# A graph attention layer: permuted score keys, one scratch write per graph, and a reordered cycle

**Profile.** How to read it: one execution, slowest core, us unless ns; L and a number is a source line. 1 busy time by engine, 2 the same in 40 slices (tenths; PEclk the granted TensorE clock), 3 DMA queues, 4 the chain that set the end, 5 groups by cost and what they waited for, 6 DMA issues and landing times.

```text
span 800.8 us, 19668 instructions
## 1 busy us (share of the span) xinstructions
PE 703.6 (88%) x5820; PEld 607.9 (76%) x5820; DVE 468.9 (59%) x2147; ACT 516.7 (65%) x1560; POOL 455.3 (57%) x508
## 2 busy tenths in 40 slices
PE   4747499898989989898998989899998989899898
PEld 4536479687877968687886978778796878779697
DVE  5563756557575665757565665747566575756430
ACT  3442777666676857667686766767676666768533
POOL 2340765564756556575665557566555657565643
PEclk9957699999999999999999999999999999999999
DMA  8035342716344371724436172542528163341700
GB/s 252 5 98 155 93 146 69 224 43 196 96 112 137 84 207 43 213 78 134 133 80 192 44 234 56 157 131 74 178 56 235 43 189 102 106 143 39 211 27 27
DMA packets 86546, 96.99 MB, mean 121 GB/s; under 512 B 18432, under 2 KB 78080, under 8 KB 86528
## 3 DMA queue, kind: packets, MB, share of 16 engines
q1 hardware_dynamic: 83440, 96.63, 41.1%
q10 hardware_dynamic: 3088, 0.14, 0.3%
HBM read 54.80 MB, written 41.94 MB: 121 GB/s over the span
## 4 chain that ended last, share of the span: by engine, by line
PE 50%; DMA 14%; DVE 13%; ACT 13%; issue 5%; SPq 3%; POOL 1%; DVEq 0%; ACTq 0%; POOLq 0%
PE ps L296 37%; DMA pT<-blocks_dram 13%; ACT prob L569 9%; DVE prob L736 5%; PE ps L367 5%; DVE prob_blocks L753 4%; SPq L209 3%; PE ps L354 2%; ACT L569 2%; PE ps L303 2%; ACT kT L557 1%; DMA g2c<-in_L_gnn_ln_g 1%; PE ps L402 1%; DVE row_min L736 1%; PE ps L400 1%
## 5 line engine op out<-in xcount | busy, mean ns | idle before, releaser
L569 ACT ACTIVATE prob<-prob,row_min 128x128 f32<-128x128 f32 x512 | 197.9, 392 | 5.6 <-DVE row_min L736 5.4
L994 POOL TENSOR_TENSOR h_lo<-prob,h_hi 128x512 fp32r<-128x512 f32 x128 | 161.8, 1298 | 66.6 <-ACT h_hi L587 65.9
L983 POOL TENSOR_TENSOR prob<-prob,inv_sum 128x512 f32<-128x512 f32 x128 | 131.9, 1042 | 111.2 <-DVE inv_sum L744 109.0
L400 PE MATMUL ps<-w_hi,h_hi 128*128 128x256 f32 x512 | 147.1, 287 | 0.0
L402 PE MATMUL ps<-w_hi,h_lo 128*128 128x256 f32 x512 | 144.2, 282 | 0.1
L401 PE MATMUL ps<-w_lo,h_hi 128*128 128x256 f32 x512 | 144.0, 281 | 0.0
L736 DVE CUSTOM_DVE_ANT_0 prob<-ps,mask 128x128 f32<-128x128 f32 x512 | 112.1, 284 | 37.7 <-PE ps L354 35.0
L296 PE MATMUL ps<-x2T_hi,w_hi 128*128 128x512 f32 x256 | 115.1, 450 | 9.7 <-ACT x2T_hi L551 7.8
L575 ACT CAST oT_hi<-ps 128x256 fp32r<-128x256 f32 x64 | 23.9, 373 | 129.0 <-PE ps L367 129.0
L296 PE MATMUL ps<-x2T_hi,w_lo 128*128 128x512 f32 x256 | 105.5, 412 | 0.0
L582 ACT ACTIVATE prob<-ps,ff_bias 128x512 f32<-128x512 f32 x128 | 88.3, 690 | 16.5 <-PE ps L296 15.9
(11 more groups left out here) (85 smaller groups left out, 1432.4 us busy)
## 6 DMA issues: line engine op xcount, KB each, us to landing
blocks_dram<-prob_blocks SPq DMA_DIRECT2D x256, 128.0 KB, 2.4
pT<-blocks_dram SPq DMA_DIRECT2D x64, 512.0 KB, 4.6
x_in<-in_x SPq DMA_DIRECT2D x16, 512.0 KB, 3.7
x_res<-in_x SPq DMA_DIRECT2D x32, 256.0 KB, 3.2
out<-y_out SPq DMA_DIRECT2D x64, 128.0 KB, 3.6
pT<-in_L_gnn_W SPq DMA_DIRECT2D x2, 1024.0 KB, 10.1
adj_in<-in_adj SPq DMA_DIRECT2D x16, 64.0 KB, 3.3
stage_a<-in_L_gnn_Wq SPq DMA_DIRECT2D x1, 256.0 KB, 5.5
```

The source lines that it names most:

```text
L400: pe.matmul(ps[:, bank, 0:H], h_hi[:, f, rows], w2_hi[:, f, :], start=(f == 0), stop=False)
L569: last = act.activation(prob[:, j, h, :], prob[:, j, h, :], ACT.Exp, bias=row_min[:, j, h:h + 1], scale=-1.0, accum_out=row_sum[:, j, h:h ...
L983: nc.gpsimd.tensor_tensor(prob[:, j, hs, :], prob[:, j, hs, :], inv_sum[:, j, hs].unsqueeze(2).broadcast_to([P, R, S]), ALU.mult).then_inc ...
L994: nc.gpsimd.tensor_tensor(h_lo[:, f, :], h_f32[:, f, :], h_hi[:, f, :], ALU.subtract).then_inc(h_lo_ok, 1)
```

**Timings so far.**

| what | value |
|---|---|
| median of 3 runs | 802.16 us (798.62 to 802.59) |
| the profiled execution | 802.67 us, its span 800.8 us |
| granted TensorE clock, mean | 0.955 of full speed |
| busy: TensorE, ScalarE, VectorE, GpSimd | 703.6, 516.7, 468.9, 455.3 us |
| the chain that ended last, by engine | TensorE 50%, DMA 14%, VectorE 13%, ScalarE 13% |
| of it, the transfer `pT<-blocks_dram` | 13% |

**Computes.**

```python
nx = _layernorm(x, ln1_g, ln1_b)
q = (nx @ Wq + bq).reshape(B, S, HEADS, HEAD_DIM)      # k and v alike
scores = jnp.einsum('bqhd,bkhd->bhqk', q, k) / np.sqrt(HEAD_DIM)
scores = jnp.where(adj_mask[:, None, :, :], scores, NEG)
attn = jax.nn.softmax(scores, axis=-1)
out = jnp.einsum('bhqk,bkhd->bqhd', attn, v).reshape(B, S, H)
x = x + out @ Wo + bo
nx = _layernorm(x, ln2_g, ln2_b)
return x + jax.nn.gelu(nx @ W1 + b1, approximate=False) @ W2 + b2
```

**Patch.** The scores' product writes its keys in another order (position b*32+k holds key 4k+b), and the mask is built in that order. A graph's blocks are then written to the scratch by one transfer of 4 KB for each partition, where four transfers stood, and read back in pieces of 1 KB, where pieces of 4 KB stood. The list of SyncE has each graph's read right behind its write. On TensorE four up products (one before) stand ahead of the first `attend`, and the last one comes after two of the q and k products of the next group. The lists of ScalarE, VectorE and GpSimd are reordered to match: the activation tables are loaded by an instruction of their own ahead of the work that uses them, the copy of `x2T` stands ahead of the last exponentials, `x2_hat_b` and the low part of `x2T` stand within the softmax, and the last block transpose of a group falls into the next cycle. The first and last cycles and their PSUM banks follow suit.

```diff
@@ -205,20 +213,18 @@
             def send_blocks(j, blocks):
 
                 hold_for(sp, blocks_ok, blocks, sp_passed)
-                for a in range(R):
-                    sp.dma_start(blocks_dram[j, :, :, a, :].rearrange("b k f -> k b f"),
-                                 prob_blocks[a * D:(a + 1) * D, j % 2, :, :, :].rearrange("k b h q -> k b (h q)")
-                                 ).then_inc(blocks_out[j], 16)
+                sp.dma_start(blocks_dram[j].rearrange("a k b f -> (a k) (b f)"),
+                             prob_blocks[:, j % 2, :, :, :].rearrange("p b h q -> p (b h q)")).then_inc(blocks_out[j], 16)
 
             def fetch_probs(i, j, attended):
 
-                hold_for(sp, blocks_out[j], i * 64 + 64, sp_passed)
+                hold_for(sp, blocks_out[j], i * 16 + 16, sp_passed)
                 wait(sp, pe_pv, attended)
                 if isinstance(i, int) and i == 0:
                     wait(sp, ff_lo_ok, KC + 2)
                     wait(sp, ff_mm, 1)
-                sp.dma_start(pT[:, j, :, :, :].rearrange("p a h q -> p (a h q)"),
-                             blocks_dram[j].rearrange("b k a f -> (b k) (a f)")).then_inc(pT_in[j], 16)
+                sp.dma_start(pT[:, j, :, :, :].rearrange("p a h q -> p a (h q)"),
+                             blocks_dram[j].rearrange("a k b f -> (k b) a f")).then_inc(pT_in[j], 16)
...
@@ -235,46 +241,37 @@
             load_weight(stage_c[:, :, :], W2, wc_in)
             load_x_res(0, 0, 0)
             load_x_res(0, 1, 2)
-            load_group(1, G)
+            load_x(1, G)
+            load_adj(1, G)
             send_blocks(0, 1)
             for j in range(G):
                 if j < 3:
                     send_blocks(j + 1, j + 2)
                 fetch_probs(0, j, j - G + 1)
+            load_x(2, 2 * G)
             load_x_res(1, 0, G)
-            load_group(2, 2 * G)
+            load_adj(2, 2 * G)
             load_x_res(1, 1, G + 2)
-            send_blocks(0, G + 1)
             for j in range(G):
-                if j < 3:
-                    send_blocks(j + 1, G + j + 2)
+                send_blocks(j, G + j + 1)
                 fetch_probs(1, j, j + 1)
             with sp.Fori(1, NG - 2) as i:
                 two_ahead = sp.snap(i * G + 2 * G)
                 ahead = [sp.snap(i * G + G + 2 * pair) for pair in range(2)]
                 behind = [sp.snap(i * G - G + j) for j in range(G)]
+                load_x(i + 2, two_ahead)
                 load_x_res(i + 1, 0, ahead[0])
-                load_group(i + 2, two_ahead)
+                load_adj(i + 2, two_ahead)
                 load_x_res(i + 1, 1, ahead[1])
-                send_blocks(0, i * G + G + 1)
-                send_blocks(1, i * G + G + 2)
-                fetch_probs(i + 1, 0, i * G + 1)
-                store(i - 1, 0, behind[0])
-                send_blocks(2, i * G + G + 3)
-                fetch_probs(i + 1, 1, i * G + 2)
-                store(i - 1, 1, behind[1])
-                send_blocks(3, i * G + G + 4)
-                fetch_probs(i + 1, 2, i * G + 3)
-                fetch_probs(i + 1, 3, i * G + 4)
-                store(i - 1, 2, behind[2])
-                store(i - 1, 3, behind[3])
+                for j in range(G):
+                    send_blocks(j, i * G + G + j + 1)
+                    fetch_probs(i + 1, j, i * G + j + 1)
+                    store(i - 1, j, behind[j])
             last = NG - 1
             load_x_res(last, 0, last * G)
...
@@ -351,8 +348,8 @@
                         for r in range(R):
                             part = slice(r * D, (r + 1) * D)
                             at = (j % 2) * KC * P + c * P
-                            last = pe.matmul(ps[:, SCORES + r, at:at + P], qT[part, c, rows], kT[part, c, rows],
-                                             start=True, stop=True)
+                            last = pe.matmul(ps[:, SCORES + r, at:at + P].rearrange("p (b k) -> p k b", b=R), qT[part, c, rows],
+                                             kT[part, c, rows], start=True, stop=True)
                 last.then_inc(pe_score, 1)
 
             def attend(i, j):
...
@@ -443,33 +440,31 @@
                 last.then_inc(bias_mm, 1)
 
             def up_and_attend(i, m, with_next):
-                mlp_up(m, 0)
+                for f in range(4):
+                    mlp_up(m, f)
                 wait(pe, y_ok, Y_START + m * G - 1)
                 attend(i, 0)
-                mlp_up(m, 1)
-                mlp_up(m, 2)
+                mlp_up(m, 4)
+                mlp_up(m, 5)
                 wait(pe, y_ok, Y_START + m * G)
                 project(i, 0)
                 attend(i, 1)
-                mlp_up(m, 3)
-                mlp_up(m, 4)
+                mlp_up(m, 6)
+                if with_next:
+                    transpose_x(i + 1)
+                mlp_up(m, 7)
                 project(i, 1)
                 attend(i, 2)
-                mlp_up(m, 5)
-                if with_next:
-                    transpose_x(i + 1)
-                mlp_up(m, 6)
-                project(i, 2)
-                attend(i, 3)
-                mlp_up(m, 7)
 
             def cycle(i):
                 m = i - 1
                 wait(pe, max_ok, i * G * KC + G * KC)
                 up_and_attend(i, m, True)
-                q_k(i + 1, m, (0,))
+                q_k(i + 1, m, (0, 1))
+                project(i, 2)
+                attend(i, 3)
+                q_k(i + 1, m, (2, 3))
                 project(i, 3)
-                q_k(i + 1, m, (1, 2, 3))
                 values(i + 1, (0,))
                 wait(pe, h_ok, m * FC + FC)
...
@@ -504,13 +499,15 @@
                 i, m = NG - 1, NG - 2
                 wait(pe, max_ok, i * G * KC + G * KC)
                 up_and_attend(i, m, False)
+                mlp_down(m, 0, LAST_DOWN_BANKS)
+                project(i, 2)
+                attend(i, 3)
+                mlp_down(m, 1, LAST_DOWN_BANKS)
                 project(i, 3)
-                mlp_down(m, 0)
-                wait(pe, x2_ok, i * G + G)
-                mlp_down(m, 1)
-                mlp_down(m, 2)
+                mlp_down(m, 2, LAST_DOWN_BANKS)
+                wait(pe, y_ok, Y_START + m * G + 2)
                 mlp_transpose(i)
-                mlp_down(m, 3)
+                mlp_down(m, 3, LAST_DOWN_BANKS)
                 for f in range(FC):
                     if f < 4:
...
@@ -586,7 +583,11 @@
                 wait(act, h_ok, m * FC + (f + 1))
                 act.copy(h_hi[:, f, :], h_f32[:, f, :]).then_inc(h_hi_ok, 1)
 
+            def load_table(function):
+                act.activation(table_out[:, :], table_in[:, :], function)
+
             def softmax(i):
+                load_table(ACT.Exp)
                 value(i, 0)
                 value(i, 1)
                 exps(i, 0, 0)
@@ -594,40 +595,42 @@
                 exps(i, 0, 1)
                 exps(i, 1, 0)
                 exps(i, 1, 1)
-                for j in (2, 3):
-                    for c in range(KC):
-                        exps(i, j, c)
-
-            def hidden(i, m, with_next):
+                exps(i, 2, 0)
+                exps(i, 2, 1)
+                exps(i, 3, 0)
+                if not (isinstance(i, int) and i == 0):
+                    copy_T(i - 1, x2T_hi, X2T, pe_x2T, x2T_hi_ok)
+                exps(i, 3, 1)
+
+            def hidden(i, m):
+                load_table(ACT.Gelu)
+                for f in range(3):
+                    gelu(m, f)
+                    hidden_hi(m, f)
+                gelu(m, 3)
                 attn_hi(i, 0)
-                gelu(m, 0)
-                hidden_hi(m, 0)
-                gelu(m, 1)
-                hidden_hi(m, 1)
-                attn_hi(i, 1)
-                gelu(m, 2)
-                hidden_hi(m, 2)
-                gelu(m, 3)
                 hidden_hi(m, 3)
-                attn_hi(i, 2)
                 gelu(m, 4)
                 hidden_hi(m, 4)
                 gelu(m, 5)
-                if with_next:
-                    copy_T(i + 1, xT_hi, XT, pe_xT, xT_hi_ok)
+                attn_hi(i, 1)
                 hidden_hi(m, 5)
                 gelu(m, 6)
-                attn_hi(i, 3)
+
+            def cycle(i):
+                m = i - 1
+                hidden(i, m)
+                copy_T(i + 1, xT_hi, XT, pe_xT, xT_hi_ok)
                 hidden_hi(m, 6)
                 gelu(m, 7)
+                attn_hi(i, 2)
                 hidden_hi(m, 7)
-
-            def cycle(i):
-                hidden(i, i - 1, True)
-                for b in range(2 * KC):
-                    q_k(i + 1, b)
+                q_k(i + 1, 0)
+                q_k(i + 1, 1)
+                attn_hi(i, 3)
+                q_k(i + 1, 2)
+                q_k(i + 1, 3)
                 softmax(i + 1)
-                copy_T(i, x2T_hi, X2T, pe_x2T, x2T_hi_ok)
 
             def first_cycle():
                 copy_T(1, xT_hi, XT, pe_xT, xT_hi_ok)
...
```

(147 more changed lines are left out.)

**Outcome.** Run time went down by 7.3%.

The changed kernel takes 743.44 us (742.31 to 744.39), the kernel before, timed beside it, 802.38 us (798.62 to 802.71). The ratio is 0.927, with a 95% interval of 0.9242 to 0.9299. Its profiled execution has a span of 741.8 us, 59.0 us less than the 800.8 us of before, at a mean granted clock of 0.968 of full speed, where it was 0.955.

What follows compares the result with a forecast made beforehand. The prediction took the round of a group's softmax, not TensorE's work, as the bound. 3.2 us less in each of 14 cycles (45 us) plus 5 us from the first and last: 802 less 50, 752 us, between 738 and 774.

Steps and rivals of the forecast that it cites:

- What bounds the kernel: In the loop, a group's softmax round sets the 46.10 us cycle, not TensorE, which has 3.0 to 4.4 us of slack.
- The cover: Ahead of the first attention, three more up products give 4.7 us more work, against a longest wait of 2.2 us.
- the allowance for the smaller pieces of the read: Probabilities' read from the scratch: should smaller pieces make its 3.8 us become 6, the up products still cover it.
- The first read behind the second write: On the old lists, the first graph's read starts at 418.74, only after the second graph's write; the new lists end this.
- The write: Blocks' transfer to the scratch: three writes per graph less are issued; no size given.
- The size of a cycle: Loop cycles of 42.9 us at a clock near 0.97, 3.2 us less in each of 14 cycles, 45 us.
- The ends: The first and last cycles have the same waits and should give 5 us more.
- The way to the other side: Scores' permuted PSUM write four times as long: 7 us a cycle, 112 us over 16 groups, 864 us; slower given 0.05.

**Why the prediction was right, and where its sizes were off.**

The forecast was 752 us with a range of 738 to 774; 743.44 us was measured.

**The main cause.** Before, the loop's cycle of 46.1 us was set by one group's round: scores, softmax, scratch, attention, the next group's products. TensorE stood idle for 4.4 us of it (46.10 less 41.71 us busy, at full clock), nearly all of it waiting for the probabilities to come back. After, four up products, about 5.8 us of work, stand ahead of the first attention instead of one, the read has landed when it is needed, and the cycle is TensorE's own 41.5 us of work plus 0.3 us. The waits for the reads fell from 43.0 us in all to 1.0 us. The new lists of the four compute engines alone, with the old layout and SyncE's old list, took 745.20 us and so gave 56 of the 59 us. The half of these lists up to the last attention, which has the four up products, took 754.20 us and gave 47 us by itself, with the first read issued as late as ever, 18.0 us after the scores. The four up products without the other moves of that half were not run, so that their own share is argued from these times and not measured.

**What bounds the kernel.** The forecast read two neighbouring cycles of the same 46.10 us at clocks of 0.96 and 1.00, and took from it that TensorE did not set the time. That was right, and a run showed it directly: with SyncE's list alone changed the clock was 1.00 in twelve cycles on end, and each took 46.3 us.

**The cover.** The forecast set 4.7 us of further up products against a longest wait of 2.2 us in one cycle. Measured, the three took 4.4 us (three quarters of 5.84 us), and the longest wait of the run was 2.6 us. This step held. So did the allowance for the smaller pieces of the read: the forecast let it grow from 3.8 to 6 us, and its median went from 4.6 to 4.2 us.

**The first read behind the second write.** The forecast named this as part of the fault. It is true of the lists, but with SyncE's list alone changed the kernel was slower, 808.76 us: each read stands right behind its own write, SyncE idles through each write's landing, and the first read left 1.6 us sooner but the third 2.2 us later. In the changed kernel this costs nothing, since no read is waited for.

**The write.** The forecast counted three writes fewer for each graph and gave them no price. By itself the layout (permuted keys, one write) was worth 28 us, 772.34 us, because it shortens the round: the second attention came 2.2 us sooner after the scores, and the cycle was 2.0 us shorter. On top of the new lists no gain from it could be resolved (746.02 us without it, with an overlapping interval). The forecast left the softmax part of the lists out (table loads ahead of the work, the copy of `x2T` ahead of the last exponentials, VectorE's new order): alone it took 765.16 us, 36 us less. The single gains of 47.1, 36.1 and 28.5 us make 111.7 us, against 59 measured together. All three draw on the same 4.3 us of a cycle above TensorE's own work, and none of them reaches that floor alone (cycles of about 42.4, 43.4 and 44.1 us, against 41.8).

**The size of a cycle.** This is the term that was mis-sized: the forecast was 42.9 us a cycle, from a clock near 0.97 and half a microsecond of idle time, and 45 us over 14 cycles. Measured were 41.8 us, and 56.1 us over 13. The clock of after is 1.00 in every cycle from 129 us on. In before, every second cycle had a mean clock of 0.96. Windows of 4 us show where in such a cycle it was lower (TensorE's busy us, granted clock, DMA share, GB/s):

```profile
372.00:376.00 4.00, 1.71 (x7) 1.00 0.92 244
376.00:380.00 4.00, 3.76 (x25) 0.71 0.74 205
380.00:384.00 4.00, 3.80 (x31) 0.86 0.93 342
384.00:388.00 4.00, 4.00 (x34) 1.00 0.66 200
```

The grant fell right behind the wait for the read (2.4 us, until 376.24 us), to means between its two levels, 1.2 and 2.4 GHz, and was whole again 8 us later. The forecast carried this lower clock over, and it went. That the waits caused it is not shown: with SyncE's list alone changed TensorE waited longer for the reads, 54.4 us in all against 43.0, in shorter pieces, and the clock was 1.00 in all twelve cycles looked at. Of the 59.0 us, 45.7 are less idle time of TensorE (97.2 to 51.5 us, span less busy) and 13.3 less busy time (703.6 to 690.3 us). The second part is mostly the lower clock: of fourteen windows of one cycle each, from 124.5 to 769.9 us of before, the seven at 0.96 had 43.0 to 43.5 us of TensorE busy, the seven at 1.00 had 41.4 to 42.1 us. As long as the round set the cycle, these slow stretches cost no time.

**The ends.** The forecast gave 5 us for the first and last cycles, since they have the same waits. Outside the 13 cycles 3.0 us came: of the 43.0 us of waits for the reads only 2.8 us lie there.

**The way to the other side.** The forecast feared that the permuted write to PSUM could make the scores' products four times as long. It did not, and the 864 us of that case did not come. The batch of 32 on the timeline, first before and then after (start us, us, engine, line, operation):

```profile
407.72 1.17 PE L354 MATMUL ps<-kT,qT 32*128 32x128 f32 x32 [0.17 <-DVE row_min L736]
```

```profile
380.02 1.17 PE L351 MATMUL ps<-kT,qT 32*128 32x128 f32 x32 [0.24 <-DVE row_min L744]
```

The Trainium skill, in the section "Specifications (TRN2)" of "PSUM — Partial Sum Buffer", says of PSUM's 8-byte lines that "any non-contiguous AP slows matmuls significantly". By that the batch should have grown; here, with float32 operands and the columns of each group of four 128 bytes apart, the trace does not agree.

**What to carry to other kernels.**

Where a cycle keeps its length whatever the granted clock, look for a round of dependent steps, and put work that is ready ahead of the first instruction that waits for it; shortening the steps helps only as long as the round is longer than the busiest engine's own work. Gains of such parts do not add, so price each against the floor and not against the time of before. A lower clock that is seen right behind waits may go with them: give the forecast a bound at either level. A transfer queue that waits for each write before the next is issued is harmless only while nobody waits for its later reads.

**What the runs showed of the hardware.**

Products that write the columns of each group of four to PSUM 128 bytes apart took the same 1.17 us for 32 as products that write them side by side.

GpSimd's mask, written in the same order, took longer (engine, operation, min/median/max ns, first and last start), before and after:

```profile
L958 POOL TENSOR_SCALAR mask<-adj_in x1: 622/622/622, 443.1 to 443.1; 128x512 f32<-128x512 uint8 x1
```

```profile
L963 POOL TENSOR_SCALAR mask<-adj_in x2: 1131/1132/1132, 411.9 to 453.7; 128x512 f32<-128x512 uint8 x2
```

It is one instruction a cycle on an engine that is busy 28.3 of 41.8 us, and the kernel with the new lists and the old layout, without these 0.5 us, was not faster (746.02 us).

The granted clock did not fall behind every wait: the windows of 372 to 376 us and of 420 to 424 us of before had nearly the same busy time (1.71 and 1.80 us), and a fall followed only the first. The waits for the reads in the two cycles were 2.4 and 0.2 us, and 2.2 and 1.6 us. What tells them apart was not found.

The table load took 1.28 us on ScalarE in each of its 30 places, before and after. The Trainium skill, in the section "What ACT_TABLE_LOAD costs" of "ScalarE: Activation LUTs", gives 1283 ns for the load itself; the trace agrees.
